# A macaron block with long causal attention: the work that runs beside each chunk's attention is spread over a longer stretch, from the chunk's first unit and to its last but two

## The chip, the cores and the metric

One core of a Trainium2 chip runs the program. Its engines are TensorE (PE, matmuls), ScalarE (ACT, activations), VectorE (DVE), GpSimd (POOL) and SyncE (SP, whose queue issues the DMAs). Each works through its own instructions in the order in which they were written, and they wait for each other by semaphores. The metric is the device time of one execution in microseconds (us), lower is better; a kernel's time is the median over its runs.

## The reference

The input x is [1, 4096, 256] in float32. The block is a feed-forward half step, attention, and the same feed-forward half step again, each on a layer norm of x without gains:

```python
x = x + 0.5 * ffn(_layernorm(x))
x = x + attn(_layernorm(x))
x = x + 0.5 * ffn(_layernorm(x))
# ffn(x): base_W x + base_b + shared low-rank path (R=16) + six routed low-rank
#         paths (R=16), weighted by the two largest of a softmax over 6 logits
# attn:   16 heads of 16; q and k layer-normed per head with gains, scaled,
#         causal mask, softmax over up to 4096 keys, times v, times Wo, plus bo
```

## The kernel before, in words

**Tiling.** The 4096 tokens are cut into 8 chunks of 512 (`CH`, `NC`), each of 4 tiles of 128 rows (`TC`). x of a chunk is kept in one of 4 slots (`XS`): chunk c uses slot c % 4, so x of chunk c + 4 can only be loaded when chunk c has been written out. The 16 heads are cut into 4 groups of 4.

**The attention units.** The attention of a chunk is a list of units (`attention_units`). A unit is 1024 columns of scores: PE multiplies keys by queries into two PSUM banks (`scores`, 3 such slots), ACT takes the exponential of all 1024 columns in one instruction (line 720), and, for the first five units of a group, POOL zeroes what the causal mask forbids (line 674). Then PE multiplies the values by the result (`values`, once per batch, mostly of two units). Chunk c has 4 x (5 + 8c) units: 84, 116, 148, 180, 212 and 244 for chunks 2 to 7. `UNIT0[c]`, called u0 in the scheduler, is the first unit of chunk c, and u1 that of chunk c + 1. Scores are issued two units ahead of the exponential. After a group's last batch DVE transposes the sums out of PSUM (`gather`, line 1096) and divides them (`divide`, lines 1101 and 1103). The gather of a chunk's last group falls at the first unit of the next chunk, and its divide one unit later.

**The side work.** Everything else of the block is written between the units:

- `front(0, 0, c)`: the first feed-forward step of chunk c. Its first item, `moments0 (c, 0)`, is four BATCH_NORM_STATS on DVE (line 751), which wait for x of chunk c to be loaded. `moments0 (c, 1)` is four BATCH_NORM_AGGREGATE and an addition on DVE (lines 755, 757) and a power on POOL (line 661). `scale0` (line 772) and the rest follow.
- `prepare(c)`: the second layer norm, q, k and v of chunk c. Its last items, `heads`, end in DMAs that write q and k out (line 534) and read k back into `keys` (line 540). The queries of a group of heads are read by `fetch` (lines 552, 553: eight DMAs), which must wait until the last scores of the same group of the chunk before have been taken (semaphore `s_ok`).
- `output(c)`: `turnout` for two halves, on DVE (lines 1111, 1113, 1115), and `projout` for two halves: 12 matmuls on PE, which wait for both turnouts (semaphore `att_ok`), and an addition into x on DVE (line 1121).
- `back(c)`: the second feed-forward step of chunk c (`front(1, 2, c)`), whose two `outer1` items end in a DMA that writes half of the chunk to the output (line 608), and then `load`, which on SP waits until both halves have landed and loads x of chunk c + 4 into the slot that is now free (line 528).

**What sets the order.** `schedule` writes one list, `ORDER`, and every engine goes through its own part of it. Each side list is spread evenly by weight over a range of units (`spread(items, first, last)`). During chunk c: `prepare(c + 1)`, for c from 3 (`LONG`) on with `front(0, 0, c + 1)` ahead of it; `output(c - 1)` at u0 + 4 to u0 + 8; and from c = 2 on `back(c - 2)`. In chunk 7 there is no next chunk to prepare, and `back` of chunks 5 and 6 is spread. So x of chunk c + 2 is loaded by `back(c - 2)` in chunk c and read first by `front` in chunk c + 1; this holds for x of chunks 4, 5, 6 and 7, that is at the boundaries from chunk 2 to 3, 3 to 4, 4 to 5 and 5 to 6.

Within a unit the order is: exp, mask, scores of the unit after next, fetches that have become free, divide, values and gather, and then the side items of that unit, the `prepare` list ahead of `output` and `back`.

Of the kernel before, what the change touches and what calls it, by code (L numbers as in the profile page):

```python
# [23 lines left out]
NC = T // CH  # L24
# [14 lines left out]
LONG = 3  # L39
# [45 lines left out]
def front(f, ln, c):  # L85

    yield 1.7, f"moments{ln}", (c, 0)
    yield 1.7, f"moments{ln}", (c, 1)
    for a in range(2):
        yield 0.8, f"scale{ln}", (c, a)  # L90
    for a in range(2):
        yield 1.5, f"turn{ln}", (c, a)
    yield 2, f"inner{f}", c
    for k in range(3):
        yield 1.2, f"route{f}", (c, k)
    yield 1.5, f"weigh{f}", c
    yield 1.5, f"turnin{f}", c
    for a in range(2):
        yield 2.5, f"outer{f}", (c, a)


def prepare(c):

    yield 1.7, "moments1", (c, 0)
    yield 1.7, "moments1", (c, 1)
    for a in range(2):
        yield 0.8, "scale1", (c, a)
    for a in range(2):
        yield 1.5, "turn1", (c, a)
    yield 0, "addbo", c  # L110
    if c == 0:
        yield 0, "balance", 0
    tiles = range(TC * c, TC * (c + 1))
    for n in tiles:
        yield 1.8, "qk", n
        if n > tiles[0]:
            yield 0.7, "squares", n - 1
        yield 0.3, "square", n
    yield 1.8, "value", (c, 0)
    yield 0.7, "squares", tiles[-1]  # L120
    for k in range(3):
        yield 1.3, "roots", (c, k)
    yield 1.8, "value", (c, 1)
    for n in tiles:
        yield 0.7, "norm", n
    for b in BLOCKS:
        yield 2.5, "heads", (c, b)


def output(c):  # L130

    if c < NC - 1:
        yield 1.5, "turnout", (c, 0)
    for stage, a in (("turnout", 1), ("projout", 0), ("projout", 1)):
        yield 1.5, stage, (c, a)


def back(c):

    yield from front(1, 2, c)  # L140
    yield 0, "load", c + XS


def spread(items, first, last):

    items = list(items)
    total = sum(w for w, _, _ in items)
    at, steps = 0.0, {}
    for w, stage, n in items:
        steps.setdefault(first + int(at / total * max(last - first, 1)), []).append((stage, n))  # L150
        at += w
    return steps


def startup():

    after = {("scale0", (0, 1)): [("sizes", 0)], ("turn0", (0, 1)): [("weight", 0)], ("route0", (0, 2)): [("weight", 1), ("weight", 2)],
             ("turnin0", 0): [("sizes", 1)], ("outer0", (0, 1)): [("weight", 3), ("weight", 4), ("weight", 5), ("weight", 6)]}
    for _, stage, n in front(0, 0, 0):
        yield stage, n  # L160
        yield from after.get((stage, n), [])


def together(*lists):
    steps = [spread(items, 0, 400) for items in lists]
    for k in range(401):
        for s in steps:
            yield from s.get(k, [])


def schedule():
    yield from startup()
    for stage, n in together(prepare(0), front(0, 0, 1)):
        yield stage, n
        if stage == "heads" and n[1] in (2, 3):
            for g in range(2):
                yield "fetch", (0, 2 * (n[1] - 2) + g)
    yield "scores", 0
    yield "scores", 1
    side = {}  # L180
    for c in range(NC):
        lists = []
        u0, u1 = UNIT0[c], UNIT0[c + 1]
        if c + 1 < NC:

            ahead = front(0, 0, c + 1) if c >= LONG else ()
            lists.append(spread(itertools.chain(ahead, prepare(c + 1)), u0 + 6 if c >= LONG else u0, max(u1 - 12, u0 + 6)))
        if c + 2 <= LONG:
            lists.append(spread(front(0, 0, c + 2), u0, u1 - 2))
        if c >= 1:  # L190
            lists.append(spread(output(c - 1), u0 + 4, u0 + 8))
        behind = [c - 2] if 2 <= c < NC - 1 else [c - 2, c - 1] if c == NC - 1 else []
        if behind:
            lists.append(spread(itertools.chain(*map(back, behind)), u0 + 10, u1 - 2 if c == NC - 1 else u1 - 20))
        for u in range(UNIT0[c], UNIT0[c + 1]):
            side[u] = [q for steps in lists for q in steps.get(u, [])]
    values, groups, scored, split = [], [], set(), set()
    fetches = [(c, g) for c in range(1, NC) for g in range(NG)]

    def scores(u):  # L200
        yield "scores", u
        c, g = UNITS[u][:2]
        if u == GROUP_UNITS[c, g][-1]:
            scored.add((c, g))

    def fetch_ready():
        while fetches and (fetches[0][0] - 1, fetches[0][1]) in scored and (fetches[0][0], fetches[0][1] // 2) in split:
            yield "fetch", fetches.pop(0)

    for u in range(NU):  # L210
        yield "exp", u
        if UNITS[u][3] is not None:
            yield "mask", u
        if u + 2 < NU:
            yield from scores(u + 2)
            yield from fetch_ready()
        b = BATCH_OF[u]
        if BATCHES[b][2][-1] == u:
            values.append((u + (2 if BATCHES[b][3] else 1), b))
        if groups and groups[0][0] <= u:  # L220
            k = groups.pop(0)[1]
            yield "divide", k
            if k == NG * (NC - 1) + 1:
                yield "turnout", (NC - 1, 0)
        while values and values[0][0] <= u:
            b = values.pop(0)[1]
            yield "values", b
            if b in GROUP_END:
                yield "gather", GROUP_END[b]
                groups.append((u + 1, GROUP_END[b]))  # L230
        for stage, n in side[u]:
            yield stage, n
            if stage == "heads" and n[1] >= 2:
                split.add((n[0], n[1] - 2))
                yield from fetch_ready()
    for _, b in values:
        yield "values", b
        if b in GROUP_END:
            yield "gather", GROUP_END[b]
            groups.append((NU, GROUP_END[b]))  # L240
    for _, k in groups:
        yield "divide", k
    for _, stage, n in itertools.chain(output(NC - 1), back(NC - 1)):
        yield stage, n


ORDER = list(schedule())


# [1128 lines left out]
```

## Time and profile before

| what | value |
|---|---|
| median of 3 runs | 1304.47 us (1304.38 to 1305.86) |
| profiled execution | 1305.86 us, its span 1304.1 us |
| PE busy | 1136.6 us (87% of the span) |
| ACT busy | 1016.7 us (78%) |
| DVE busy | 473.3 us (36%) |
| POOL busy | 242.5 us (19%) |
| DMA | 26 GB/s mean |
| granted clock of PE, mean | 0.955 of full speed |

The page's rows in 40 slices of the span show ACT rising from 0 to 8 tenths over the first ten slices and mostly at 8 or 9 tenths from then to the last but one. PE is at 6 to 9 tenths from the fourth slice to the last but two. Matmuls are pipelined and their ends are modelled, so a PE shown busy is not PE at its peak. The attention runs from the first exponential at 98.7 us to the last near 1260 us; what comes before is the start-up, and what comes after is the output and the second feed-forward step of the last chunk.

### The profile page before, as it was taken

Reading aid. Unit: us, or ns where it says so; the run is one execution under the profiler, and the core shown is the slowest. Engines: PE = TensorE matmul, PEld = TensorE weight load, DVE = VectorE, ACT = ScalarE, POOL = GpSimd, SP = SyncE. Lnnn points to the kernel's source line nnn. Section 1 sums busy time; section 2 is a strip of 40 time slices with the busy share of each in tenths; the row PEclk is TensorE's granted clock in tenths of the full one; section 3 lists DMA queues with packets and bytes.
Section 4 is the critical chain, followed back from the end, with each engine's and each line's share of the span. In section 5 each row is a group of like instructions: output and inputs, shape, how many; then the busy total and the mean of one; then the engine's idle time right before and its main releaser. Section 6 shows DMA issues by size and latency. Waiting matters only on the chain.

```text
span 1304.1 us, 22761 instructions
## 1 busy us (share of the span) xinstructions
PE 1136.6 (87%) x8884; PEld 364.7 (28%) x8884; DVE 473.3 (36%) x1180; ACT 1016.7 (78%) x1132; POOL 242.5 (19%) x377
## 2 busy tenths in 40 slices
PE   2646777899899989999999999999999999999974
PEld 2432322323233322323223222222222222212222
DVE  4664654445355434443332331432322311022113
ACT  3203546768888799888998999999999999999960
POOL 2223423221322131121201211111202101010000
PEclk9677889999999999999999999999999999999985
DMA  5011200200300020000200002000001100000000
GB/s 134 1 35 48 80 3 9 74 1 17 95 6 1 18 91 9 1 1 33 82 2 1 1 9 90 19 1 1 1 9 46 46 1 1 17 1 1 9 9 17
DMA packets 39672, 33.37 MB, mean 26 GB/s; under 512 B 8786, under 2 KB 39496, under 8 KB 39560
## 3 DMA queue, kind: packets, MB, share of 16 engines
q1 hardware_dynamic: 37360, 31.74, 8.3%
q8 instruction: 73, 1.20, 0.4%
q10 hardware_dynamic: 2200, 0.12, 0.1%
q14 instruction: 39, 0.32, 0.1%
HBM read 18.73 MB, written 12.85 MB: 24 GB/s over the span
## 4 chain that ended last, share of the span: by engine, by line
PE 60%; ACT 17%; DVE 11%; issue 8%; POOL 2%; ACTq 1%; SPq 0%; DMA 0%; DVEq 0%; POOLq 0%
PE ps L1127 56%; ACT ring L720 16%; PE ps L1169 2%; PE ps L1230 1%; DVE xnT L1115 1%; DVE xnT L792 1%; DVE st L751 1%; POOL ring L674 1%; DVE area L1111 1%; PE ps L1189 1%; DVE oT L1096 1%; DVE xnT L1113 1%; DVE xnT L790 1%; DVE area L772 1%; POOL rstd L661 0%
## 5 line engine op out<-in xcount | busy, mean ns | idle before, releaser
L720 ACT ACTIVATE ring<-ps 128x1024 f32<-128x1024 f32 x1056 | 985.3, 1132 | 131.2 <-PE ps L1127 129.6
L1127 PE MATMUL ps<-ring,vf 128*17 128x512 f32 (+3 forms) x4608 | 561.4, 564 | 11.0 <-POOL ring L674 9.6
L1127 PE MATMUL ps<-queries,keys 50*128 50x512 f16 (+3 forms) x2304 | 378.3, 368 | 49.3 <-ACT ring L720 16.5
L1127 PEld LDWEIGHTS ps<-queries,keys 50*128 50x128 f16 x2304 | 93.8, 93 | 518.2 <-ACT ring L720 458.3
L674 POOL TENSOR_SCALAR_AFFINE_SELECT ring<-ring 128x256 f32<-128x256 f32 (+1 forms) x224 | 105.0, 487 | 436.0 <-ACT ring L720 434.0
L1127 PEld LDWEIGHTS ps<-ring,vf 128*17 128x17 f32 x4608 | 80.0, 96 | 178.1 <-issue 144.6
L1096 DVE STREAM_TRANSPOSE oT<-ps 128x512 f32<-128x512 f32 x32 | 22.9, 716 | 155.3 <-PE ps L1127 155.2
L790 DVE CAST xnT<-ps 128x512 f16<-128x512 f32 x34 | 23.4, 688 | 140.1 <-PE ps L1169 140.1
L661 POOL TENSOR_TENSOR rstd<-var,minus_half 128x4 f32<-128x4 f32 x24 | 24.4, 1017 | 258.2 <-DVE var L757 258.0
L924 DVE SCALAR_TENSOR_TENSOR x<-ps,power,x 128x512 f32<-128x512 f32 x32 | 24.0, 750 | 122.8 <-PE ps L1127 122.8
L1127 PE MATMUL ps<-baseT,xnT 128*128 128x256 f16 x384 | 59.5, 297 | 6.2 <-DVE area L792 1.6
L1127 PE MATMUL ps<-qkT,xnT 128*128 128x512 f16 x192 | 52.3, 413 | 8.3 <-DVE xnT L792 6.9
L486 POOL TENSOR_TENSOR sq<-area 128x512 f32<-128x512 f32 x32 | 33.8, 1057 | 125.3 <-DVE ss L929 53.5
L1169 PE MATMUL ps<-ident,area 128*128 128x128 f32 x192 | 34.9, 313 | 23.7 <-DVE area L772 15.8
L1127 PEld LDWEIGHTS ps<-baseT,xnT 128*128 128x128 f16 x384 | 38.0, 105 | 29.4 <-issue 7.3
L709 ACT ACTIVATE area<-ps 128x512 f32<-128x512 f32 (+1 forms) x16 | 9.6, 597 | 45.8 <-PE ps L1127 29.2
L772 DVE TENSOR_SCALAR area<-x,mv,rstd 128x256 f32<-128x256 f32 x96 | 35.1, 421 | 21.6 <-POOL rstd L661 21.5
L792 DVE TENSOR_TENSOR xnT<-ps,xnT 128x512 f16<-128x512 f32 x48 | 33.0, 690 | 19.5 <-ACT xnT L709 18.3
L1127 PE MATMUL ps<-woT,xnT 128*128 128x256 f16 x192 | 28.2, 306 | 9.5 <-DVE xnT L1115 6.8
L1169 PEld LDWEIGHTS ps<-ident,area 128*128 128x128 f32 x192 | 23.3, 155 | 45.1 <-issue 31.9
L1127 PE MATMUL ps<-bT,area 113*128 113x256 f16 x192 | 34.8, 294 | 0.0
L751 DVE BATCH_NORM_STATS2 st<-x 128x6 f32<-128x256 f32 x96 | 33.3, 411 | 3.5 <-issue 3.4
(150 smaller groups left out, 652.5 us busy)
## 6 DMA issues: line engine op xcount, KB each, us to landing
parts_d<-split SPq DMA_DIRECT2D x32, 256.0 KB, 2.6
keys<-parts_d SPq DMA_DIRECT2D x96, 64.0 KB, 2.3
queries<-parts_d SPq DMA_DIRECT2D x192, 32.0 KB
x<-in_x SPq DMA_DIRECT2D x8, 512.0 KB, 4.6
out_x<-x SPq DMA_DIRECT2D x16, 256.0 KB, 2.1
queries<-shift_d SPq DMA_DIRECT2D x64, 4.0 KB
ring<-in_base_W SPq DMA_DIRECT2D x1, 256.0 KB, 4.5
ring<-in_Wq SPq DMA_DIRECT2D x1, 256.0 KB, 6.5
```

What stands on the lines that cost most here:

```text
L486: e.tensor_tensor(sq[:, :], qn[:, n % TC, :], qn[:, n % TC, :], ALU.mult).then_inc(K.sq_ok, 1)
L661: pool.tensor_tensor(rstd[ln][:, :], var[ln][:, 0, :], minus_half[:, :].broadcast_to([P, TC]), ALU.pow).then_inc(main.rstd_ok[ln], 1)
L674: m = pool.affine_select(out=tiles[:, part, :], in_=tiles[:, part, :], compare_op=ALU.is_ge, fill=0.0, base=0, pattern=[[0, len(range(8)[p ...
L720: act.activation(probs[:, u % RING, :], bank(2 * (u % SLOTS), 2), ACTF.Exp, bias=0.0, scale=1.0).then_inc(exp_ok, 1)
L751: dve.bn_stats(st[ln][:, i, :], x[:, i, :]).then_inc(*own.up())
L772: m = dve.tensor_scalar(xn[ln][:, i, :], x[:, i, :], mv[ln][:, i, 0:1], rstd[ln][:, i:i + 1], ALU.subtract, ALU.mult)
L790: dve.tensor_copy(high, src).then_inc(*K.own.up())
L792: dve.tensor_tensor(low, src, high, ALU.subtract).then_inc(K.read, 1)
L924: dve.scalar_tensor_tensor(out=x, in0=bank(K.bank[key]).rearrange("p (n d) -> p n d", n=2), scalar=power[0][:, 5:6], in1=x, op0=ALU.mult, ...
L1096: dve.transpose(oT[:, :], bank(ACC)).then_inc(acc_read, 1)
L1127: return pe.matmul(o, lhsT, rhs, start=start, stop=stop, skip_group_check=True)
L1169: m = pe.transpose(b[:, ib * D + i * P:ib * D + (i + 1) * P], xn[ln][:, 2 * a + i, ib * P:(ib + 1) * P], ident[:, :])
```

## The change

Two ranges in `schedule` are changed. The list of `front(0, 0, c + 1)` and `prepare(c + 1)` begins at u0 for every chunk; before, it began at u0 + 6 from chunk 3 on. The list of `back(c - 2)` ends at u1 - 2 for every chunk; before, it ended at u1 - 20 in chunks 2 to 6 and at u1 - 2 in chunk 7. Since each list is spread evenly, all its items move. No instruction is added or removed; DMAs of x are only issued at other places. What changes is the order in chunks 2 (only `back`) and 3 to 6 (both lists).

```diff
         if c + 1 < NC:
 
             ahead = front(0, 0, c + 1) if c >= LONG else ()
-            lists.append(spread(itertools.chain(ahead, prepare(c + 1)), u0 + 6 if c >= LONG else u0, max(u1 - 12, u0 + 6)))
+            lists.append(spread(itertools.chain(ahead, prepare(c + 1)), u0, max(u1 - 12, u0 + 6)))
...
         behind = [c - 2] if 2 <= c < NC - 1 else [c - 2, c - 1] if c == NC - 1 else []
         if behind:
-            lists.append(spread(itertools.chain(*map(back, behind)), u0 + 10, u1 - 2 if c == NC - 1 else u1 - 20))
+            lists.append(spread(itertools.chain(*map(back, behind)), u0 + 10, u1 - 2))
```

**The load of x on the SP queue, at the end of chunk 3.** In the rows, `parts_d<-split` writes q and k of chunk 4, `keys<-parts_d` reads k back, each pair of `queries` rows is half a fetch, and `x<-in_x` loads x of chunk 5. Before:

```order
L534 DMA parts_d<-split 128x2x512 [waits m_low_ok]
L528 DMA x<-in_x 128x4x256 [waits out_done1]
L534 DMA parts_d<-split 128x2x512 [waits m_low_ok]
L540 DMA keys<-parts_d 16x4x512 [waits m_parts_out3]
L540 DMA keys<-parts_d 16x4x512 x5
L552 DMA queries<-parts_d 16x2x512 [waits m_parts_out1,s_ok]
L552 DMA queries<-parts_d 16x2x512 x2
```

And with the change, from the second-last write of q and k on; the last fetch of the chunk is the one that waits for the chunk's last scores:

```order
L552 DMA queries<-parts_d 16x2x512 x3
L553 DMA queries<-shift_d 2x2x512
L608 DMA out_x<-x 128x2x256 [waits m_read]
L552 DMA queries<-parts_d 16x2x512 [waits m_parts_out1,s_ok]
L552 DMA queries<-parts_d 16x2x512 x2
L553 DMA queries<-shift_d 2x2x512
L552 DMA queries<-parts_d 16x2x512 x3
L553 DMA queries<-shift_d 2x2x512
L528 DMA x<-in_x 128x4x256 [waits out_done1]
```

The load has moved from ahead of the last write of q and k, its keys and the two last fetches to behind all of them. It stands so at all four boundaries at which x is loaded.

**DVE at the boundary from chunk 3 to 4.** `x_in5` is the semaphore of the load of x of chunk 5. Before, from the gather of chunk 3's last group on:

```order
L1096 STREAM_TRANSPOSE oT<-ps 128x512 [waits m_own,pv]
L1101 RECIPROCAL den<-oT 128x16 [waits acc_read]
L1103 TENSOR_TENSOR att<-oT,den 128x16x16 [waits m_own]
L1111 STREAM_TRANSPOSE area<-att 128x512 [waits m_own]
L1113 CAST xnT<-area 128x512 [waits m_own]
L1115 TENSOR_TENSOR xnT<-area,xnT 128x512 [waits m_own]
L1111 STREAM_TRANSPOSE area<-att 128x512 [waits m_own]
L1113 CAST xnT<-area 128x512 [waits m_own]
L1115 TENSOR_TENSOR xnT<-area,xnT 128x512 [waits m_own]
L751 BN_STATS st<-x 128x6 [waits x_in5]
```

And with the change:

```order
L1096 STREAM_TRANSPOSE oT<-ps 128x512 [waits m_own,pv]
L751 BN_STATS st<-x 128x6 [waits x_in5]
L751 BN_STATS st<-x 128x6 x3
L1101 RECIPROCAL den<-oT 128x16 [waits acc_read]
L1103 TENSOR_TENSOR att<-oT,den 128x16x16 [waits m_own]
L755 BN_AGGR mv<-st 128x2 [waits m_own]
L755 BN_AGGR mv<-st 128x2 x3
L757 TENSOR_SCALAR var<-mv 128x4 [waits m_own]
L1111 STREAM_TRANSPOSE area<-att 128x512 [waits m_own]
```

The wait for the load of x stood behind the divide and both turnouts and now stands ahead of them. At the boundary from chunk 2 to 3 two instructions of `scale0` (line 772) have also moved ahead of the second turnout. The matmuls of `projout`, which wait for both turnouts, stand on PE where they stood.

## Rows read from the trace of the kernel before

**Rows 1.** The page: busy time of the engines; the chain that ended last.

```profile
PE 1136.6 (87%) x8884; PEld 364.7 (28%) x8884; DVE 473.3 (36%) x1180; ACT 1016.7 (78%) x1132; POOL 242.5 (19%) x377
...
PE 60%; ACT 17%; DVE 11%; issue 8%; POOL 2%; ACTq 1%; SPq 0%; DMA 0%; DVEq 0%; POOLq 0%
```

**Rows 2.** Chunks 2 to 6: stretch, length, busy time of line 720, clock, DMA, GB/s.

```profile
249.30:351.80 102.50, 79.46 (x85) 0.97 0.12 34
351.80:481.90 130.10, 109.58 (x117) 1.00 0.09 29
481.90:637.50 155.60, 138.24 (x150) 1.00 0.09 27
637.50:818.50 181.00, 166.94 (x182) 1.00 0.08 23
818.50:1027.50 209.00, 196.46 (x213) 1.00 0.06 17
```

**Rows 3.** Timeline, chunk 4, PE: start, length, line, operation, count, idle before.

```profile
614.38 0.61 PE L1127 MATMUL ps<-queries,keys 50*128 50x512 f16 x4
...
615.90 0.60 PE L1127 MATMUL ps<-queries,keys 50*128 50x512 f16 x4
...
630.08 0.92 PE L1127 MATMUL ps<-queries,keys 50*128 50x512 f16 x4
...
631.91 0.92 PE L1127 MATMUL ps<-queries,keys 50*128 50x512 f16 x4
```

**Rows 4.** Timeline of DVE at the boundary from chunk 4 to 5.

```profile
639.38 0.72 DVE L1096 STREAM_TRANSPOSE oT<-ps 128x512 f32<-128x512 f32 x1 [14.50 <-PE ps L1127]
640.13 0.25 DVE L1101 RECIPROCAL den<-oT 128x16 f32<-128x16 f32 x1
...
640.88 0.71 DVE L1111 STREAM_TRANSPOSE area<-att 128x512 f32<-128x512 f32 x1
...
644.23 0.69 DVE L1115 TENSOR_TENSOR xnT<-area,xnT 128x512 f16<-128x512 f32 x1
644.84 1.40 DVE L751 BATCH_NORM_STATS2 st<-x 128x6 f32<-128x256 f32 x4
```

**Rows 5.** The same boundary, PE: the first projout.

```profile
645.07 1.47 PE L1127 MATMUL ps<-woT,xnT 128*128 128x256 f16 x12 [0.28 <-DVE xnT L1115]
```

**Rows 6.** Timeline of SP, chunk 6 to 7: first and last DMAs of the last fetch.

```profile
1026.16 1.24 SPq L552 DMA_DIRECT2D queries<-parts_d  x3
...
1029.04 0.28 SPq L553 DMA_DIRECT2D queries<-shift_d  x1
```

**Rows 7.** Timeline of DVE, same boundary: the gather.

```profile
1029.54 0.72 DVE L1096 STREAM_TRANSPOSE oT<-ps 128x512 f32<-128x512 f32 x1 [16.33 <-PE ps L1127]
```

**Rows 8.** Line 528, the loads of x: issue time, and time to landing.

```profile
L528 SPq DMA_DIRECT2D x<-in_x x8: 436/458/508, 0.8 to 807.1; - x8
...
DMA to landing us min/median/max: 4.0/4.6/7.1
```

**Rows 9.** Timeline, chunk 5's start: the rest of moments0 and scale0.

```profile
650.03 0.37 DVE L755 BATCH_NORM_AGGREGATE mv<-st 128x2 f32<-128x6 f32 x4
650.43 0.17 DVE L757 TENSOR_SCALAR var<-mv 128x4 f32<-128x4 f32 x1
650.69 1.02 POOL L661 TENSOR_TENSOR rstd<-var,minus_half 128x4 f32<-128x4 f32 x1 [7.08 <-DVE var L757]
...
651.95 1.38 DVE L772 TENSOR_SCALAR area<-x,mv,rstd 128x256 f32<-128x256 f32 x4
```

**Rows 10.** Chunk 2: busy (count) of PE, PEld, DVE, ACT, POOL; clock, DMA, GB/s.

```profile
255.80:259.20 3.40, 1.47 (x16) 0.92 (x17) 2.99 (x6) 1.84 (x3) 0.06 (x1) 1.00 0.00 0
259.20:262.60 3.40, 3.40 (x17) 0.73 (x16) 1.40 (x3) 1.02 (x1) 0.68 (x1) 0.50 0.00 0
262.60:266.00 3.40, 3.40 (x32) 1.75 (x28) 0.75 (x1) 1.50 (x2) 1.67 (x1) 0.99 0.00 0
```

**Rows 11.** Timeline of PE in the same stretch: the first projout of chunk 1.

```profile
258.36 1.91 PE L1127 MATMUL ps<-woT,xnT 128*128 128x256 f16 x12 [1.82 <-DVE xnT L1115]
```

## The prediction

> **What bounds the kernel now.** I read the page first. PE is busy for 87% of the span and ACT for 78%, and the chain that ended last runs over PE for 60% and over ACT for 17% [rows 1]: two engines share the bound, so the next view has to tell them apart by stage. The stretches of the chunks do that [rows 2]. The length of a stretch less the busy time of line 720 is the time in which no exponential ran: 23.0 us in chunk 2, 20.5 in chunk 3, 17.4, 14.1 and 12.5 in chunks 4, 5 and 6. ACT would be the bound if nothing disturbed it, and each chunk of side work costs it 12 to 23 us.
>
> The timeline shows how. Where no side work stands between the units, two batches of scores (two units each) start 1.83 us apart, and PE waits for ACT; where PE works to catch up behind a side item they start 1.52 us apart [rows 3]. So PE has (1.83 - 1.52) / 2 = 0.155 us of slack in each unit, and a side item on PE costs ACT what that slack and the two units of scores ahead don't cover. The stretch that the change opens to side work, the last units of a chunk, runs at the pace of ACT now.
>
> The last view is the boundary between two chunks, instruction by instruction, because the change puts the load of x there. I count from G, the start of the gather of a chunk's last group. From G the work on DVE is one unbroken row: gather, divide, two turnouts, the last ending at 644.92, G + 5.54 [rows 4]. The first projout on PE starts at 645.07, G + 5.69, and had waited 0.28 us for that last turnout [rows 5]. The boundaries into chunks 3, 4, 6 and 7 have the same row of instructions at the same distances to within 0.02 us; the one from 6 to 7 stands for them [rows 7]. So there is no slack at this place: what holds DVE up between G and the second turnout holds PE up, PE takes its work in order, and the scores behind projout leave ACT idle.
>
> **The change, part by part.** Nothing is added, so the sum has three terms, all of moved work.
>
> *The load of x comes late.* It is issued on SP behind the chunk's last fetch, as the rows of the order show, and that fetch waits for the last scores of the chunk. How late that is, the boundary from chunk 6 to 7 shows, where the last fetch already has nothing ahead of it: its first DMA starts at 1026.16, its last ends at 1029.32 [rows 6], and the gather there starts at 1029.54 [rows 7]. The load is then issued at G - 0.2. It lands 4.6 us after that in the median of 8 loads, 4.0 at the least and 7.1 at the most [rows 8]: x is there at G + 4.4. The wait of SP for the output DMAs ends earlier, since the last `outer1` stands 8 to 20 units ahead.
>
> DVE now meets the wait for x right behind the gather. From G + 4.4 it has four BATCH_NORM_STATS, 1.40 us; the divide, 0.75 us (640.13 to 640.88); the four aggregations and the addition, 0.57 us (650.03 to 650.60); and the two turnouts, 4.04 us (640.88 to 644.92) [rows 4, 9]. That ends at G + 11.2, and projout starts 0.15 us behind it, at G + 11.3, where it started at G + 5.69: 5.6 us later. From chunk 2 to 3 two of the four instructions of scale0 stand ahead of the second turnout too, 1.38 / 2 = 0.69 us, so 6.3 us. Together 3 x 5.6 + 6.3 = 23.1 us. POOL's power (1.02 us) runs beside the turnouts. It also stands ahead of one or two masks of the new chunk's first units at the boundaries 2 to 3 and 3 to 4, and PE needs these; they would come at about G + 8.5, ahead of projout's own wait, so I count nothing more. Behind the waiting `projout` on PE are the scores of the next units, and ACT waits for those; PE's lead over ACT is used up there already, since PE arrives with 0.28 us of waiting now. Bounds: with the shortest landing 0.6 us less at each boundary (20.7), with the longest 2.5 us more (33.1).
>
> The Trainium skill's page "DMA: Bandwidth & Descriptors", section "Anatomy of one DMA", says that DMA engines never wait on semaphores and that the issuing sequencer does; by that rule everything behind a waiting fetch on SP is late with it, and rows 6 agree, where a gap of 3.1 us stands ahead of the last fetch. The same section's fit, 2.0 us and the bytes at 436 GB/s, gives an estimate of 3.2 us for these 512 KB; by it the first term would be 17.5 us. The shortest landing in this trace is 4.0 us, and I stay with the trace.
>
> *The clock of PE.* PE will stand still for most of 6 us at each of the four boundaries. One boundary of the kernel before already shows what follows: from chunk 1 to 2 the first projout waited 1.82 us for the turnouts [rows 11], PE was busy for 1.47 of 3.4 us around it, and in the 3.4 us that followed the granted clock was 0.50, the level of 1.2 GHz; PE started 17 matmuls in them, and 32 in the next 3.4 us at full clock [rows 10]. Half of 3.4 us, 1.7 us, is lost where PE has more work than time, and behind a stalled projout it has. Four times this is 6.8 us. Bounds: nothing, if the low stretch falls into the stall itself, and twice as much, 13.6 us, if the stall brings on two of them.
>
> The page "TensorE: Matmul & The Clock Gate" of the Trainium skill, section "HAM oscillation", describes a kernel in which each wait for a DMA lets the gate close, so that each following burst begins at half rate; it counts half of the throttled time as the loss. That is the term above, worked out the same way from this trace.
>
> *The lists are spread thinner.* The ceiling of the gain is the slack of the units that become usable: 18 in each of chunks 2 to 6 and 6 in each of chunks 3 to 6, 114 x 0.155 = 17.7 us. But not all side work fits into slack, since single items are longer than PE's lead: chunk 6 has more slack (212 units, 32.9 us) than it needs and still loses 12.5 us. So I go by how the loss falls from chunk to chunk [rows 2]. Chunks 3 and 4 have the same side work over ranges of 98 and 86 units, and of 130 and 118, 35% more on average, and the loss falls by 3.1 us. The change widens the ranges of chunk 3 to 104 and 104 units, 13% on average: 3.1 x 13 / 35 = 1.2 us. In the same way chunk 4 (10% against 25%, for 3.3 us) gains 1.3 us, chunk 5 (8% against 20%, for 1.6 us) 0.6 us, and chunk 6 about 0.4 us. Chunk 2, with the second list alone, I take at 1.0 us like its neighbours. Sum 4.5 us. Bounds: 17.7 us of gain, and 3 us of loss, as the first items of `front` now come close behind the two projouts, where PE is behind.
>
> *Sum.* 1305.9 for the profiled execution, + 23.1 + 6.8 - 4.5 = 1331.3 us. The median of the runs before is 1.4 us under the profiled one, so the forecast for the median is 1330 us, 2.0% slower.
>
> **The rivals.**
>
> *The clock holds.* The stall of PE is broken up by the masked batches that it can still do, and no low stretch falls on work: 1330 - 6.8 = 1323 us. For it speaks that part of the low stretch can pass while PE stands; against it, that one third of this stall was enough at the boundary from chunk 1 to 2 [rows 10, 11].
>
> *The load is there in time.* If x landed before G + 0.7, DVE would not wait, but statistics and aggregation stand ahead of the turnouts all the same: 1.40 + 0.57 = 1.97 us, with 0.69 once, 8.6 us in all, less 4.5: 1308.5 us. Against it is the order itself, in which the load is behind the last fetch four times. Halfway to it is a load that lands about G + 2.5, for 1317 us.
>
> *Faster than before: the thinner spread wins.* One mechanism, the slack of the last 18 units, taken at its ceiling of 17.7 us, decides if the boundaries cost less than that; with 8.6 us for them this gives 1295 us. It needs both the ceiling and the load in time. Against it is chunk 6, where slack is in excess and does not help. With the ceiling and the full stalls the time is 1317 us, still slower.
>
> *The stall is worse than counted.* Landings near the longest, or two low stretches of the clock at each boundary: 1337 to 1340 us.
>
> **How the numbers follow.** Forecast (1326 to 1335): 0.51. Clock holds (1319 to 1326): 0.20. A half-size stall or a larger gain (1310 to 1319): 0.12. Worse: 0.10. Load in time (1306 to 1310): 0.04. Faster: 0.02; no effect: 0.01. The range of 1313 to 1338 leaves out about a third of the half-size case, half of the worse one and the last three, together 0.16. What a measurement can tell from no change is about 0.2%, 2.6 us. Slower by more: 0.96. Within: 0.02. Faster: 0.02.
>
> **What would show it.** In the timeline of the changed kernel, at the boundaries 2 to 3, 3 to 4, 4 to 5 and 5 to 6: the BATCH_NORM_STATS behind the gather wait for the DMA of x until G + 4 to 5; the first projout starts at G + 11 to 12 with several us of waiting for DVE; ACT has a gap of about as much; and a stretch at clock 0.5 follows. The boundary from 6 to 7 is as before. Chunks 3 to 6 show a few tenths to 1.3 us less idle time of ACT apart from the boundary. I am wrong if the load is issued well before G, if projout starts near G + 6, or if the time without exponentials falls in chunks 3 to 6 as a whole.

## The result, and the profile after

The changed kernel takes 1328.38 us (median of 4 runs, 1325.44 to 1329.65), the kernel before 1304.43 us beside it (1302.98 to 1305.86): a ratio of 1.018, 95% interval 1.0158 to 1.0203. The forecast was 1330 us. The profiled execution's span went from 1304.1 to 1328.4 us, 24.3 us more.

The page of the changed kernel, busy times and the chain that ended last:

```profile
PE 1145.9 (86%) x8884; PEld 367.9 (28%) x8884; DVE 468.8 (35%) x1180; ACT 1017.4 (77%) x1132; POOL 238.7 (18%) x377
...
PE 60%; ACT 16%; DVE 10%; issue 7%; POOL 2%; DMA 1%; SPq 1%; ACTq 1%; DVEq 0%; POOLq 0%
```

Against [rows 1] the number of instructions is the same and the busy times hardly move (PE's by 9.3 us); the chain now has 1% each of DMA and of SP's queue, which it did not have. The page alone would not tell where 24 us went. The stretches of chunks 2 to 6 do (length, busy time of line 720 and its count, granted clock, DMA share, GB/s):

```profile
250.50:346.20 95.70, 79.18 (x86) 0.98 0.11 33
346.20:481.60 135.40, 109.68 (x117) 0.97 0.09 28
481.60:648.40 166.80, 138.37 (x150) 0.97 0.09 26
648.40:837.50 189.10, 167.51 (x182) 0.98 0.07 21
837.50:1051.80 214.30, 196.62 (x214) 0.98 0.06 18
```

Set beside [rows 2]: chunk 2 is 6.8 us shorter, chunks 3 to 6 are 5.3, 11.2, 8.1 and 5.3 us longer, and the granted clock, 1.00 in chunks 3 to 6 before, is 0.97 or 0.98. Two movements of opposite sign, then, in different places.

The boundary from chunk 4 to 5, which [rows 4, 5] show of before. First DVE, then PE, then ACT, with the idle time ahead of an instruction and what ended it in brackets:

```profile
650.12 0.72 DVE L1096 STREAM_TRANSPOSE oT<-ps 128x512 f32<-128x512 f32 x1 [14.98 <-PE ps L1127]
653.81 1.41 DVE L751 BATCH_NORM_STATS2 st<-x 128x6 f32<-128x256 f32 x4 [2.97 <-DMA x<-in_x]
655.13 0.24 DVE L1101 RECIPROCAL den<-oT 128x16 f32<-128x16 f32 x1
...
657.10 0.43 DVE L1113 CAST xnT<-area 128x512 f16<-128x512 f32 x1
...
659.37 0.69 DVE L1115 TENSOR_TENSOR xnT<-area,xnT 128x512 f16<-128x512 f32 x1
...
660.21 2.72 PE L1127 MATMUL ps<-woT,xnT 128*128 128x256 f16 x12 [4.69 <-DVE xnT L1115]
...
665.24 1.79 PE L1127 MATMUL ps<-woT,xnT 128*128 128x256 f16 x12
...
663.57 1.02 ACT L720 ACTIVATE ring<-ps 128x1024 f32<-128x1024 f32 x1 [6.69 <-PE ps L1127]
667.45 13.01 ACT L720 ACTIVATE ring<-ps 128x1024 f32<-128x1024 f32 x14 [2.86 <-PE ps L1127]
```

The reader sees the forecast's chain link by link. DVE waits for the DMA of x right behind the gather; the divide and the turnouts come behind; PE waits 4.69 us for the last of them; ACT waits 6.69 us for PE. With G the start of the gather, projout starts at G + 10.1, before at G + 5.7. The first projout then takes 2.72 us for its 12 matmuls, before 1.47 us: the slow clock.

The boundary from chunk 3 to 4 is worse. SP's queue, then DVE, PE and ACT:

```profile
477.45 2.67 SPq L540 DMA_DIRECT2D keys<-parts_d  x6
...
483.51 0.40 SPq L608 DMA_DIRECT2D out_x<-x  x1
484.01 1.34 SPq L552 DMA_DIRECT2D queries<-parts_d  x3
...
488.11 0.40 SPq L528 DMA_DIRECT2D x<-in_x  x1
...
491.96 1.40 DVE L751 BATCH_NORM_STATS2 st<-x 128x6 f32<-128x256 f32 x4 [7.87 <-DMA x<-in_x]
...
496.35 1.06 PE L1127 MATMUL ps<-ring,vf 128*17 128x256 f32 x8 [8.14 <-POOL ring L674]
498.80 2.72 PE L1127 MATMUL ps<-woT,xnT 128*128 128x256 f16 x12 [1.39 <-DVE xnT L1115]
...
502.15 1.03 ACT L720 ACTIVATE ring<-ps 128x1024 f32<-128x1024 f32 x1 [12.03 <-PE ps L1127]
```

SP issues one DMA behind the other from 477.45 on without a pause: the keys, a fetch of eight DMAs, an output, the last fetch. So the load is issued at 488.11, G + 4.7 (G is 483.38), and DVE waits 7.87 us. PE waits 8.14 us for a mask, since POOL stands at the power that belongs to the same late statistics, and 1.39 us more for the turnouts; ACT stands for 12.03 us.

At the boundary from chunk 2 to 3 the last turnout on DVE, and PE:

```profile
361.02 0.69 DVE L1115 TENSOR_TENSOR xnT<-area,xnT 128x512 f16<-128x512 f32 x1
...
359.18 1.91 PE L1127 MATMUL ps<-ring,vf 128*17 128x384 f32 x16 [7.80 <-POOL ring L674]
...
362.36 1.48 PE L1127 MATMUL ps<-woT,xnT 128*128 128x256 f16 x12
```

Here PE waits for a mask alone, until 359.18. The masked products of values that it then has to do keep it past the end of the last turnout at 361.71, and projout starts without any wait of its own.

The granted clock around two of these waits (length, then busy time of PE, PEld, DVE, ACT and POOL with counts, clock, DMA share, GB/s):

```profile
488.40:491.80 3.40, 0.00 (x0) 0.00 (x0) 0.00 (x0) 1.73 (x2) 0.00 (x0) 1.00 0.48 164
491.80:502.00 10.20, 4.26 (x25) 1.89 (x26) 6.83 (x18) 0.00 (x0) 1.62 (x2) 0.50 0.00 0
655.70:659.10 3.40, 0.00 (x0) 0.00 (x0) 3.23 (x11) 1.17 (x2) 1.03 (x1) 1.00 0.00 0
659.10:665.90 6.80, 5.69 (x26) 2.35 (x27) 1.68 (x3) 1.02 (x1) 0.00 (x0) 0.50 0.01 2
```

PE does nothing for a stretch at full clock, and then the clock is at 0.50 (1.2 GHz) for 6.8 us, at 3 to 4 for 10.2 us, while PE works off what has piled up.

For the rest of the text one measure of a boundary is used: the time from a chunk's first exponential to its 21st, less 20 x 0.907 us, which is the pace of ACT when it waits for nothing (most exponentials that follow one another without a gap start 0.90 us apart, some 0.92). It counts all that holds ACT up in these 20 units, and so also side work that the early start has moved into them: beside the 24 matmuls of projout they hold 32 others of side work in chunk 3, before 11, and 32 in chunk 4, before 4. G and the start of projout come from the same rows as above.

| boundary | load issued, before / after | projout starts, before / after | lost in 20 units, before / after |
|---|---|---|---|
| 2 to 3 | G - 9.2 / G + 2.2 | G + 5.7 / G + 14.5 | 3.1 / 14.4 us |
| 3 to 4 | G - 6.9 / G + 4.7 | G + 5.7 / G + 15.4 | 3.0 / 15.3 us |
| 4 to 5 | G - 9.9 / G - 0.2 | G + 5.7 / G + 10.1 | 3.1 / 10.2 us |
| 5 to 6 | G - 13.4 / G - 0.2 | G + 5.7 / G + 10.0 | 3.3 / 9.3 us |
| 6 to 7 | none is waited for | G + 5.7 / G + 5.7 | 3.2 / 3.1 us |

The four boundaries lose 49.2 us where they lost 12.5: 36.7 us more. The whole is 24.3 us longer, so some 12.4 us were gained elsewhere: 6.9 in chunk 2 (6.8 by the rounded stretches above) and 6.9 in chunks 3 to 6 behind their first 20 units, of which 6.0 in chunk 3, less some 1.3 us lost ahead of chunk 2.

### The profile page after: what moved, and what is told of

Same layout as the page of the kernel before. It is cut to its first block, busy times and chain, and to the rows that moved or that the text cites. A ratio compares the mean times of both kernels' runs of the same rounds, so it can differ in the third digit from the quotient of the medians.

```text
span 1328.4 us, 22761 instructions
## 1 busy us (share of the span) xinstructions
PE 1145.9 (86%) x8884; PEld 367.9 (28%) x8884; DVE 468.8 (35%) x1180; ACT 1017.4 (77%) x1132; POOL 238.7 (18%) x377
## 4 chain that ended last, share of the span: by engine, by line
PE 60%; ACT 16%; DVE 10%; issue 7%; POOL 2%; DMA 1%; SPq 1%; ACTq 1%; DVEq 0%; POOLq 0%
PE ps L1127 56%; ACT ring L720 16%; PE ps L1169 2%; PE ps L1230 1%; DVE st L751 1%; DMA x<-in_x 1%; SPq L552 1%; DVE xnT L1115 1%; DVE xnT L792 1%; PE ps L1189 1%; POOL ring L674 1%; DVE area L1111 1%; DVE area L772 1%; POOL rstd L661 1%; DVE area L946 1%
## 5 line engine op out<-in xcount | busy, mean ns | idle before, releaser
L674 POOL TENSOR_SCALAR_AFFINE_SELECT ring<-ring 128x256 f32<-128x256 f32 (+1 forms) x224 | 101.9, 473 | 453.9 <-ACT ring L720 451.8
L1169 PE MATMUL ps<-ident,area 128*128 128x128 f32 x192 | 34.9, 312 | 25.3 <-DVE area L772 16.1
L1127 PE MATMUL ps<-woT,xnT 128*128 128x256 f16 x192 | 33.0, 340 | 19.1 <-DVE xnT L1115 16.4
L790 DVE CAST area<-ps 113x512 f16<-113x512 f32 x12 | 8.3, 692 | 85.5 <-PE ps L1189 85.5
L780 DVE COPY area<-ps 128x512 f32<-128x512 f32 x20 | 13.8, 692 | 63.2 <-PE ps L1127 63.1
```

Source lines behind the costliest of these rows:

```text
L674: m = pool.affine_select(out=tiles[:, part, :], in_=tiles[:, part, :], compare_op=ALU.is_ge, fill=0.0, base=0, pattern=[[0, len(range(8)[p ...
L790: dve.tensor_copy(high, src).then_inc(*K.own.up())
L1127: return pe.matmul(o, lhsT, rhs, start=start, stop=stop, skip_group_check=True)
L1169: m = pe.transpose(b[:, ib * D + i * P:ib * D + (i + 1) * P], xn[ln][:, 2 * a + i, ib * P:(ib + 1) * P], ident[:, :])
```

## The experiments

Theory A is that of the forecast: what stands on DVE between the gather and the second turnout, the wait for x above all, is paid by PE and ACT in full. Rival B is that the loss lies in the lists themselves, in how they are spread. Ratios are against the kernel before, run beside each kernel on the same chip. The lines of a diff are against the changed kernel where nothing else is said. Lengths, waits and losses are from one traced execution of each kernel; chunk 1, whose order is the same in seven of the traces, takes 87.7 to 90.7 us in them.

**The back list alone.** Range of the first list as before, of the second as changed.

```diff
-            lists.append(spread(itertools.chain(ahead, prepare(c + 1)), u0, max(u1 - 12, u0 + 6)))
+            lists.append(spread(itertools.chain(ahead, prepare(c + 1)), u0 + 6 if c >= LONG else u0, max(u1 - 12, u0 + 6)))
```

> One half of the change: the back list ends at u1 - 2, the front and prepare list begins at u0 + 6 as before. The load of x stands behind the chunk's last fetch, as in the changed kernel, but DVE meets the wait for it behind both turnouts. Theory A (the loss is the wait for x ahead of the turnouts): x lands at G + 4 at the boundaries 4 to 5 and 5 to 6, before DVE asks for it at G + 5.5, and at about G + 6.4 and G + 8.6 at 2 to 3 and 3 to 4, which costs 1 and 3 us at most; chunk 2 keeps the 6.5 us that it gained in the changed kernel. Together about 1300 us, 4 us faster than before. Rival B (the longer back list itself, in the last 18 units, is what costs): 1315 us or more, with ACT idle in the last 20 units of the chunks.

Measured: 1294.08 us against 1303.28, ratio 0.9938 (0.9911 to 0.9966), faster than the kernel before. It has exactly SP's order of the changed kernel, so the load is as late, but it no longer costs. DVE at 3 to 4, the last instruction of the turnouts and the statistics:

```profile
474.17 0.69 DVE L1115 TENSOR_TENSOR xnT<-area,xnT 128x512 f16<-128x512 f32 x1
478.02 1.40 DVE L751 BATCH_NORM_STATS2 st<-x 128x6 f32<-128x256 f32 x4 [3.16 <-DMA x<-in_x]
```

DVE waits 3.16 us here too, but behind the turnouts. The boundary loses 5.4 us instead of 3.0, the other three 3.0 each. At this place the changed kernel loses 12.3 us more than the kernel before and this one 2.4 us, with a load that is as late: it is the place of the wait in DVE's row that decides. Rival B falls for the back list; its other half comes next. The time was 6 us lower than expected.

**The early start alone.** The first list from u0, the second to u1 - 20 as before.

```diff
-            lists.append(spread(itertools.chain(*map(back, behind)), u0 + 10, u1 - 2))
+            lists.append(spread(itertools.chain(*map(back, behind)), u0 + 10, u1 - 2 if c == NC - 1 else u1 - 20))
```

> The other half: the front and prepare list begins at u0, the back list ends at u1 - 20 as before, so the load of x is issued early. Theory A: x is there, DVE does not wait, but 2.0 us of statistics (2.7 at 2 to 3) stand ahead of the turnouts, 8.6 us in all; chunk 2 is as before. 1312 us, and up to 1319 if the clock of PE falls at each of the four boundaries as it does from chunk 1 to 2. Rival B: about 1304 us, if the early start costs nothing by itself.

Measured: 1307.17 us against 1303.28, ratio 1.0027 (1.0009 to 1.0044). DVE at 3 to 4 goes from the gather straight to the statistics, and the turnouts come late by them:

```profile
477.24 0.72 DVE L1096 STREAM_TRANSPOSE oT<-ps 128x512 f32<-128x512 f32 x1 [13.77 <-PE ps L1127]
477.88 1.36 DVE L751 BATCH_NORM_STATS2 st<-x 128x6 f32<-128x256 f32 x4
```

Projout starts at G + 8.2, 7.5, 7.0 and 7.3: 7.2 us more than before in all, where 8.6 were expected, and the four boundaries lose 14.2 us more. A slow stretch of the clock follows two of them, not four. So 14.2 of the 36.7 us that the boundaries lose in the changed kernel are there with x in time: the statistics ahead of the turnouts, side work moved into the first units, and some of the clock. The rest of chunks 3 to 6 loses 10.4 us less, and 0.3% is left. The median lies between the two times expected, theory A's 1312 and rival B's 1304: the losses at the boundaries that A names are there, but most of them are not in the whole time. Each half alone is harmless or good, and together they cost 1.8%: the early start puts the question for x ahead of the turnouts, and the long back list brings the answer late.

**PE kept busy in the wait.** The changed kernel with matmuls of the identity ahead of projout's wait, at 4 to 5 and 5 to 6.

```diff
                     b = side_bank(main, (stage, n))
+                    if c in (4, 5) and a == 0:
+                        for i in range(20):
+                            mm(b[:, 0:P], ident[:, :], ident[:, :], True, True)
                     pe.wait_ge(att_ok, 2 * (c + 1))
```

> The changed kernel, and on PE 20 matmuls of the identity by itself (128 columns, about 3.3 us) into projout's bank ahead of its wait for the turnouts, at the boundaries 4 to 5 and 5 to 6 alone, where PE waits 4.7 us. Their results are overwritten by projout. If the slow clock behind these two waits comes from PE standing still and costs what half speed over 5.7 us of work costs, 2.8 us each, the clock stays up there and the time falls by 4 to 6 us against the changed kernel. If the clock falls all the same, or its cost was hidden, the time is that of the changed kernel within 1 us.

Measured: 1320.53 us against 1303.28, ratio 1.013 (1.0094 to 1.0167). PE in this kernel at 4 to 5 (a float32 matmul counts as two):

```profile
658.99 4.73 PE L1127 MATMUL ps<-ident 128*128 128x128 f32 x40
663.79 1.48 PE L1127 MATMUL ps<-woT,xnT 128*128 128x256 f16 x12
```

Projout still starts at G + 10.1 (G is 653.66 here), since it waits for the same turnouts, but it takes 1.48 us and not 2.72, and the granted clock does not fall at either place. The two boundaries lose 7.6 and 7.3 us instead of 10.2 and 9.3, together 4.6 us less, as expected. The intervals of the two ratios (up to 1.0167 here, from 1.0158 in the changed kernel) overlap a little, so the reading rests on the boundaries in the traces, not on the medians. The traced execution took 1329.17 us, more than the median: at 2 to 3 and 3 to 4, which this edit leaves alone, the clock is at 0.50 for 10.2 and 13.7 us (6.8 and 10.2 in the changed kernel's trace), and they lose 1.8 and 0.9 us more. So a boundary differs between executions by nearly as much as is read here. What makes the reading is that at both filled places the clock stays at 1.00 and projout runs in 1.48 and 1.49 us, and that the loss over the kernel before is then 4.5 and 4.0 us, about as much as projout is late (4.4 and 4.3). In this trace the clock is a cost of its own beside the wait, 2.0 to 2.6 us at a boundary of this kind; it was seen at two boundaries of one execution.

**The load ahead of the last fetch.** The changed kernel; only the load's place on SP is another.

```diff
+        if 2 <= c < NC - 1:
+            for u in range(u1 - 5, u1):
+                side[u] = [q for q in side[u] if q[0] != "load"]
+            side[u1 - 5] = side[u1 - 5] + [("load", c - 2 + XS)]
```

> The changed kernel with the load of x alone moved on SP, from behind the chunk's last fetch to just ahead of it (u1 - 5). It still waits for the chunk's last output DMA to land, 2.2 us. In the changed kernel's trace that DMA is issued at G - 1.6, G + 0.1, G - 4.3 and about G - 4 at the four boundaries, so the load would start at about G + 0.7, G + 2.5, G - 2 and G - 2 where it started at G + 2.2, G + 4.7, G - 0.2 and G - 0.2. Theory A: 7 us less than the changed kernel, 1321 us. Rival B (the position behind the fetch does not matter): no change, 1328 us.

Measured: 1313.64 us against 1303.28, ratio 1.0094 (1.0061 to 1.0127). The load is issued at G - 0.1, G + 2.2, G - 2.0 and G - 5.1, at the first three places 2.3, 2.5 and 1.9 us earlier, and at the last, where the time came out of the wait altogether, 5.0 us. The boundaries lose 13.3, 13.0, 7.9 and 4.6 us, 10.5 us less than in the changed kernel. One DMA moved ahead of eight on one queue is worth about 0.9% here, and the position behind the fetch matters, against rival B. The gain is larger than the 7 us expected, in part because at 5 to 6 the load no longer delays anything and the slow clock goes with it.

**Where the gain lies.** The long back list in chunk 2 only, nothing else; this diff is against the kernel before.

```diff
-            lists.append(spread(itertools.chain(*map(back, behind)), u0 + 10, u1 - 2 if c == NC - 1 else u1 - 20))
+            lists.append(spread(itertools.chain(*map(back, behind)), u0 + 10, u1 - 2 if c in (2, NC - 1) else u1 - 20))
```

> The back list ends at u1 - 2 in chunk 2 (and 7, as before) and at u1 - 20 in chunks 3 to 6; the front and prepare list begins at u0 + 6 as before. It holds what of the gain lies in chunk 2. If chunk 2 carries it (its length fell by 6.9 us in the changed kernel and by 8.5 us with the back list alone), the time falls by 6 to 8 us, to 1296 us, chunk 2 has no slow stretch of the clock near 283 us, and chunks 3 to 6 are as long as before. If the forecast's sum was right, where each chunk gains about 1 us, it is 1302 us.

Measured: 1296.97 us against 1303.11, ratio 0.9956 (0.9936 to 0.9977). In the traces chunk 2 takes 94.1 us instead of 102.6, and chunks 3 to 6 are as long as before within 0.1 us. With the long list in all chunks the others change by -2.2, +3.2 (its boundary, above), -0.9 and -1.0 us. By the medians chunk 2 brings 6.1 us of the 9.2 us that the long list brings in all chunks, and the forecast had 1.0 us for it. What went there is not slack filled evenly but one bad meeting of items. The kernel before, chunk 2, DVE as the third engine, and PE:

```profile
279.70:283.10 3.40, 0.79 (x8) 0.34 (x7) 3.33 (x6) 2.22 (x3) 2.42 (x5) 1.00 0.00 0
283.10:286.50 3.40, 3.11 (x8) 0.84 (x8) 0.56 (x2) 0.00 (x0) 0.83 (x2) 0.50 0.00 0
...
283.39 2.74 PE L1127 MATMUL ps<-qkT,xnT 128*128 128x512 f16 x6 [2.90 <-DVE xnT L792]
```

And the kernel with chunk 2 alone changed, the matmuls of the same kind in the same part of the chunk:

```profile
276.43 1.47 PE L1127 MATMUL ps<-qkT,xnT 128*128 128x512 f16 x6
...
281.20 1.47 PE L1127 MATMUL ps<-qkT,xnT 128*128 128x512 f16 x6
```

Before, DVE was busy for 3.33 of 3.4 us, a projection of q and k on PE waited 2.90 us for it, and then ran at half clock, 2.74 us for what takes 1.47 otherwise. With the items of the second step moved, that wait is gone and the clock stays at 1.00. (The divide's second instruction, one of the items in DVE's way, took 1.21 us there and 0.43 us in this kernel.) This accounts for some 4 of the 8.5 us. Another 1.5 us is no gain of the edit: it lies at the boundary 1 to 2, 6.5 us against 8.0, where the order is the same. The slow stretch of [rows 10] at 259 us follows there in the traces of the kernel before and of the changed kernel, and in none of the five others with this order, though projout waits 1.82 us in all seven. The remaining 3 us were not followed to their places.

**A late start in every chunk.** The boundary from chunk 1 to 2 had the changed kernel's order all along, since the first list begins at u0 there: it loses 8.0 us in 20 units in the trace of the kernel before and 6.5 with the back list alone.

```diff
-            lists.append(spread(itertools.chain(ahead, prepare(c + 1)), u0, max(u1 - 12, u0 + 6)))
+            lists.append(spread(itertools.chain(ahead, prepare(c + 1)), u0 + 6 if c >= 1 else u0, max(u1 - 12, u0 + 6)))
```

> The back list as in the changed kernel (to u1 - 2), and the front and prepare list from u0 + 6 in chunks 1 and 2 too, where it began at u0 before. By the theory on the boundary (what stands on DVE between the gather and the turnouts is paid by PE) the boundary from 1 to 2, which loses 6.5 to 8 us in its first 20 units where the later ones lose 3, falls to about 3 us and its slow clock goes: 4 us less than with the back list alone, 1290 us. If the first chunks are so full that a shorter range costs as much as the boundary gains, no change against that kernel.

Measured: 1290.7 us against 1303.11, ratio 0.9892 (0.9863 to 0.9921). The boundary 1 to 2 loses 2.9 us, projout there starts at G + 5.7 instead of G + 7.5, and the time is that expected, 1290 us. But it is met in another place: chunk 2 as a whole takes 94.7 us, with the back list alone 94.1, so what its boundary gained was lost again behind its first 20 units. The gain stands in chunk 1, 81.9 us where it took 87.7 to 90.7; its own boundary, 0 to 1, has projout at G + 6.4 instead of G + 11.8 and loses 22.0 us instead of 25.3 with the back list alone. The boundary 3 to 4 loses 6.9 us, more than with the back list alone; a slow stretch of the clock follows it.

**The back list to u1 - 8.** The kernel with the late start, and this line changed too.

```diff
-            lists.append(spread(itertools.chain(*map(back, behind)), u0 + 10, u1 - 2))
+            lists.append(spread(itertools.chain(*map(back, behind)), u0 + 10, u1 - 2 if c == NC - 1 else u1 - 8))
```

> As the kernel with the late start, but the back list ends at u1 - 8 in chunks 2 to 6, so that the load of x is issued ahead of the chunk's last fetch. At 3 to 4 the load was issued at G + 4.9 and DVE waited 3 us for it behind the turnouts, which cost 2.4 us; here it should be issued by G + 1 and land by G + 5, and the 2.4 us go, while the 6 units given back cost at most 6 x 0.155 = 0.9 us in each full chunk. Within 2 us of the kernel with the late start, with the boundary 3 to 4 back at 3.0 us lost in 20 units.

Measured: 1296.34 us against 1303.11, ratio 0.9944 (0.9922 to 0.9967). The boundary 3 to 4 is back at 3.0 us, as expected, but the chunks are 3.2 us (chunk 2), 3.1 (3) and 2.2 (5) longer than in the kernel with the late start, and the clock falls at three places inside them (chunk 1, whose order is the same, is 1.7 us longer too). The expectation of at most 0.9 us for each was wrong, as was the forecast's way of working out such a gain: six units more or less move every item, and what counts is which items meet.

**Chunk 3 alone to u1 - 8, and the load ahead of the fetch.** Two ways to mend the boundary 3 to 4 of the kernel with the late start; first, in that kernel:

```diff
-            lists.append(spread(itertools.chain(*map(back, behind)), u0 + 10, u1 - 2))
+            lists.append(spread(itertools.chain(*map(back, behind)), u0 + 10, u1 - 8 if c == 3 else u1 - 2))
```

> The same kernel without that move, but with the back list of chunk 3 alone ending at u1 - 8. The load of x of chunk 5 is issued at about G + 0.9 and lands at G + 5, as with the list that ends at u1 - 8 in every chunk; the boundary 3 to 4 loses 3.0 us. Chunk 3 itself takes up to 3 us more (131.5 against 128.4 us). Between 1287 and 1291 us; if the end at u1 - 8 costs chunk 3 as much as the boundary gains, 1291 us.

Measured: 1290.86 us against 1305.74, ratio 0.989 (0.9863 to 0.9917): the boundary loses 3.0 us, and chunk 3 is 4.2 us longer (132.6 against 128.4), with 6.8 us of slow clock in it. It is the second of the two cases expected, no gain. The other way is the four lines that moved the load above, put into the kernel with the late start:

> The kernel with the late start in all chunks and the back list to u1 - 2, and the load of x moved on SP ahead of the chunk's last fetch (u1 - 5). In that kernel the boundary 3 to 4 loses 6.9 us in its first 20 units, 3.9 more than the others: the load is issued at G + 5.0, lands at G + 8.8, and a slow stretch of the clock follows. Ahead of the fetch it is issued at G + 2.5 and lands at G + 6.3, 0.9 us after DVE asks for it: the loss falls to 3 to 4 us, 3 us less in all, 1288 us. If the loss there is not the load's, the time stays at 1291 us.

Measured: 1287.43 us against 1305.74, ratio 0.9861 (0.9834 to 0.9888), the fastest of all. SP at 3 to 4 (G is 467.52):

```profile
467.97 0.39 SPq L612 DMA_DIRECT2D out_x<-x  x1
470.14 0.39 SPq L532 DMA_DIRECT2D x<-in_x  x1
470.63 1.33 SPq L556 DMA_DIRECT2D queries<-parts_d  x2
```

The load waits 2.2 us for the output ahead of it to land, is issued at G + 2.6, and the boundary loses 3.4 us. The clock is at 1.00 in all of chunks 2 to 6.

## Why the prediction came out as it did

The direction, the time and, in the main, the mechanism were as forecast, and the measured 1328.38 us is in the range and in the forecast's own case. But all three of its terms were off, and that the time was met within 2 us is luck: 6.8 us too little in the first two terms and 7.9 us too little in the third cancelled.

| term | forecast | measured in the trace |
|---|---|---|
| projout late, four boundaries | + 23.1 us | + 27.3 us |
| the rest lost at the boundaries, with the clock | + 6.8 us | + 9.4 us |
| lists spread thinner, and all else | - 4.5 us | - 12.4 us |
| sum (span) | + 25.4 us | + 24.3 us |

The last two measured terms are remainders, and not cleanly apart: side work that the early start moved from later units into the first 20 stands as a loss in the second and as a gain in the third. With the early start alone the boundaries lose 7.0 us beyond the lateness of projout, with no more than two slow stretches of 3.4 us each.

*The load comes late.* Right at 4 to 5 and 5 to 6, where it was issued at G - 0.2, exactly as [rows 6, 7] said. Wrong at 2 to 3 and 3 to 4, G + 2.2 and G + 4.7. The step that failed: I took the last fetch to have nothing ahead of it but its own wait, from a boundary where its queue is empty. In the shorter chunks the writes of q and k, the keys and the fetches fill SP's queue up to the chunk's end (at 6 to 7 SP stood idle from 1023.03 to 1026.16 ahead of the last fetch), 10 us of issues without a pause in the rows of 3 to 4 above. The output DMA that the load must wait for stands in the same queue, and at 3 to 4 it is itself issued only at G + 0.1. The bounds reached to late landings, not to a late issue.

*From x to projout.* Forecast were 6.9 us from the landing (G + 4.4 to G + 11.3), measured 6.4 (653.81 to 660.21), and the landing was faster than the median of before: the statistics began 3.8 to 4.2 us after the load's issue where [rows 8] have 4.6. (The fit that the forecast cites from the Trainium skill's page "DMA: Bandwidth & Descriptors", 3.2 us for this size, was made for DMAs that GpSimd issues; these loads are issued by SP, and the trace has 3.8 to 4.2 us.) Of the 0.5 us less behind the landing 0.25 is the first turnout's CAST, of which the last section tells. So where the issue was as forecast, projout was 4.4 us late and not 5.6.

*PE's lead.* That nothing absorbs the delay was right, and the fill shows it: with the clock held, the two boundaries lose 4.5 and 4.0 us more than before, and projout is 4.4 and 4.3 us late.

*The masks.* I put them at G + 8.5, ahead of projout's own wait. At 2 to 3 and 3 to 4 PE waited for one until G + 11.3 and G + 13.0, since they follow the late statistics. At 3 to 4 projout's own wait ended later all the same (G + 15.4), so this adds nothing that is not in its delay. At 2 to 3 it does add a little, and the step "ahead of projout's own wait" failed there: the work that the masks had held up ended behind the turnouts, and projout started 0.65 us after the last of them, elsewhere 0.15. Whether the masks alone would have cost was not tried.

*The clock.* The kind of cost was right and its size a little small: the low stretches were 6.8 us at three boundaries and 10.2 us at 3 to 4, not 3.4, though part of each passed while PE still stood. The filled wait puts the cost at 2.6 and 2.0 us at the two boundaries that it was made for, against 1.7. The row that the term came from was in part luck: the 1.82 us stall at 1 to 2 is in the traces of five other kernels with no fall behind it. Behind shorter stalls the fall is not certain: with the early start alone PE waited 0.75, 1.82, 1.62 and 1.87 us, and it came behind the second and the fourth. Behind the waits of 4.6 to 8.1 us of the changed kernel it came at all four boundaries. The Trainium skill's page "TensorE: Matmul & The Clock Gate", section "HAM oscillation", has a burst after a DMA wait begin at half rate; the rows agree, 12 matmuls of projout in 2.72 us behind the wait and in 1.48 us with the wait filled.

*The spread.* The step with the largest error, 4.5 us for 12.4, even if part of the 12.4 is work moved and not gained. I read the fall of ACT's idle time from chunk to chunk as an effect of density and gave chunk 2 the 1.0 us of its neighbours. It gained 6.9 us (8.5 with its list alone changed), for a good part because one meeting of items on DVE and the slow clock behind it went away. Behind the first 20 units chunks 3 to 6 changed by -6.0, -1.2, +1.1 and -0.8 us, where the forecast had -1.2, -1.3, -0.6 and -0.4. The rows that would have said so were in the trace of before: the second fall of the clock in chunk 2, at 283 us. I had left it out of the argument for a fall that suited it. Inside the chunks the sign is not even certain: moving an end from u1 - 2 to u1 - 8 cost chunk 3 3.1 us in one kernel and 4.2 in another, both times with a fall of the clock in it.

*The rivals.* "The load is there in time" was tried by the early start alone: 7.2 us later projouts where 8.6 were worked out, and 1307.2 us for its 1308.5. "The clock holds" failed: the clock fell at all four boundaries. "The thinner spread wins" failed as a whole, yet the gain was nearer to its 17.7 us than to my 4.5, though over half of it lies in chunk 2 and has little to do with the slack of the last units. The half that has it without the wait is 0.6% faster than the kernel before.

## What to carry to other kernels

When a transfer is moved, look for the first instruction that asks for it and at what stands behind that one on its engine; here, at 3 to 4, a load as late cost 2.4 us behind the turnouts, and 12.3 us ahead of them, of which 4.5 us were there with the load in time. A DMA's issue time is that of its queue, which has to be read at each place where the DMA stands, not at one. And the stalls of several us on PE were dearer here than they were long, as a slow clock came after each: the falls of the granted clock in a trace are places to look at first, though behind the short stalls (1.8 us) they came in some executions and not in others. Last, less lost at one place is no gain by itself: it has to be looked for in the length of the whole stretch, where chunk 2 of the late start did not have it.

## What the hardware showed that was not expected

The first turnout's CAST took 0.68 us in the rows of before, while POOL was zeroing masks, and 0.43 us in the changed kernel at the four late boundaries, where no mask has begun ahead of it. POOL and DVE in the kernel before, then in the changed kernel:

```profile
640.71 2.90 POOL L674 TENSOR_SCALAR_AFFINE_SELECT ring<-ring 128x256 f32<-128x256 f32 x5 [0.51 <-ACT ring L720]
...
641.63 0.68 DVE L1113 CAST xnT<-area 128x512 f16<-128x512 f32 x1
...
656.53 1.03 POOL L661 TENSOR_TENSOR rstd<-var,minus_half 128x4 f32<-128x4 f32 x1 [2.63 <-DVE var L757]
...
657.10 0.43 DVE L1113 CAST xnT<-area 128x512 f16<-128x512 f32 x1
```

It is not POOL being busy that matters, but with what: beside the power (line 661, 128x4) the CAST keeps its 0.43 us. At 6 to 7, where the changed kernel has the old order and masks again beside the CAST, it takes 0.68 us there too; at 1 to 2 it takes 0.43 us beside the power in the kernel before and 0.68 us beside a mask in the kernel with the late start.

The Trainium skill's page "SBUF — State Buffer", section "Who interferes with whom", says that a cast on VectorE can take a port pair that GpSimd needs too, and that the second to come blocks; the durations beside the masks agree with that (the mask starts 0.01 us ahead of the CAST at 4 to 5). No run here was made to test it.
